# Two of eight key tiles of the attention weights transposed by DMA as f16 pairs

**Profile.** How to read it: one execution, slowest core, us unless ns; L and a number is a source line. 1 busy time by engine, 2 the same in 40 slices (tenths; PEclk the granted TensorE clock), 3 DMA queues, 4 the chain that set the end, 5 groups by cost and what they waited for, 6 DMA issues and landing times.

```text
span 547.3 us, 8040 instructions; the slowest of 8 cores (542.8 to 547.3 us)
## 1 busy us (share of the span) xinstructions
PE 523.0 (96%) x2848; PEld 407.1 (74%) x2848; DVE 396.8 (73%) x665; ACT 387.8 (71%) x683; POOL 303.8 (56%) x277
## 2 busy tenths in 40 slices
PE   0899999999999999999989999999999999999997
PEld 0678777777777777777668877777777777777775
DVE  3744877878888888888392378888877887778853
ACT  2355888888888888877223688888888888888730
POOL 1732656566666666645363154656666666655421
PEclk9999999999999999999999999999999999999999
DMA  7116323233333333300000733233333222222004
GB/s 223 38 39 173 78 58 78 61 81 86 87 80 83 84 87 82 81 3 1 0 2 0 196 74 78 61 74 76 80 78 78 58 59 59 58 59 58 1 3 152
DMA packets 22088, 38.44 MB, mean 70 GB/s; under 512 B 3488, under 2 KB 3616, under 8 KB 22048
## 3 DMA queue, kind: packets, MB, share of 16 engines
q1 hardware_dynamic: 22048, 37.92, 28.5%
HBM read 10.65 MB, written 2.10 MB: 23 GB/s over the span
## 4 chain that ended last, share of the span: by engine, by line
PE 71%; DVE 17%; ACT 6%; issue 3%; DMA 1%; POOL 1%; SPq 0%; POOLq 0%; ACTq 0%
PE ps_t L818 16%; PE ps_s L801 14%; PE ps_qk L738 11%; PE ps_pv L836 9%; DVE neg_max L614 6%; DVE probs_t_low L626 6%; PE ps_s L881 5%; PE ps_pv L842 5%; PE ps_s L777 4%; PE ps_s L749 4%; ACT probs L454 3%; DVE head_out L639 2%; ACT probs_t L465 2%; DMA raw<-weights 1%; PE ps_t L777 1%
## 5 line engine op out<-in xcount | busy, mean ns | idle before, releaser
L350 POOL TENSOR_SCALAR probs<-probs,row_inv 128x1024 f32<-128x1024 f32 x128 | 144.4, 1128 | 149.3 <-DVE row_inv L620 142.1
L454 ACT ACTIVATE probs<-ps_s,neg_max 128x1024 f32<-128x1024 f32 x128 | 143.6, 1122 | 50.0 <-DVE neg_max L614 49.0
L626 DVE TENSOR_TENSOR probs_t_low<-ps_t,probs_t 128x512 f16<-128x512 f32 x256 | 164.0, 682 | 15.2 <-ACT probs_t L465 13.8
L465 ACT ACTIVATE probs_t<-ps_t 128x512 fp32r<-128x512 f32 x256 | 139.1, 596 | 26.8 <-PE ps_t L818 26.8
L614 DVE TENSOR_REDUCE neg_max<-ps_s 128x1 f32<-128x1024 f32 x128 | 154.3, 1206 | 0.0
L801 PE MATMUL ps_s<-k_lh,q_parts 128*128 128x512 f32 x512 | 149.3, 413 | 0.0
L818 PEld LDWEIGHTS ps_t<-cst,probs 128*128 128x128 f32 x1024 | 113.6, 140 | 41.5 <-issue 20.2
L818 PE MATMUL ps_t<-cst,probs 128*128 128x128 f32 x1024 | 138.8, 277 | 3.1 <-DVE probs_t_low L626 2.3
L801 PEld LDWEIGHTS ps_s<-k_lh,q_parts 128*128 128x128 f32 x512 | 86.9, 189 | 11.5 <-ACT probs L454 0.6
L738 PE MATMUL ps_qk<-xn,wqk 128*128 128x512 f32 x336 | 94.9, 392 | 0.0
L738 PEld LDWEIGHTS ps_qk<-xn,wqk 128*128 128x128 f32 x336 | 62.9, 188 | 15.0 <-ACT qk_full L429 0.8
(11 more groups left out here) (58 smaller groups left out, 404.2 us busy)
## 6 DMA issues: line engine op xcount, KB each, us to landing
raw<-weights SPq DMA_DIRECT2D x32, 256.0 KB, 2.7
k_lh<-qk_part SPq DMA_DIRECT2D x64, 128.0 KB, 2.3
q_parts<-qk_part SPq DMA_DIRECT2D x32, 256.0 KB, 3.1
q_parts<-qk_part SPq DMA_DIRECT2D x64, 128.0 KB, 3.1
xin<-x SPq DMA_DIRECT2D x8, 256.0 KB, 8.9
out<-xin SPq DMA_DIRECT2D x8, 256.0 KB, 2.4
cst<-consts SPq DMA_DIRECT2D x1, 128.0 KB, 3.9
par<-small SPq DMA_DIRECT2D x1, 28.0 KB, 4.5
```

The costliest lines, as they stand in the source:

```text
L350: nc.gpsimd.tensor_scalar(probs[:, s, :], probs[:, s, :], row_inv[:, g % 4:g % 4 + 1], PROB_SCALE, ALU.mult, ALU.mult).then_inc(s_norm, 1)
L454: nc.scalar.activation(probs[:, g % LAG, :].rearrange("p (b n) -> p b n", b=2), ps_s[:, b:b + 2, :], ACT.Exp, bias=neg_max[:, g % 4:g % 4 ...
L465: nc.scalar.activation(probs_t[:, 4 * b:4 * b + 4, q:q + P], ps_t[:, b, :].rearrange("p (k q) -> p k q", k=4), ACT.Copy).then_inc(s_phigh, 1)
L626: nc.vector.tensor_tensor(probs_t_low[:, 4 * b:4 * b + 4, q:q + P], ps_t[:, b, :].rearrange("p (k q) -> p k q", k=4), probs_t[:, 4 * b:4 * ...
```

**Starting point.**

- Time, median of 3 runs: 547.43 us (547.11 to 548.31)
- Profiled execution, its own time: 549.03 us
- Profiled execution, span of the slowest core: 547.3 us
- TensorE matmuls busy: 523.0 us (96%)
- VectorE busy: 396.8 us (73%)
- ScalarE busy: 387.8 us (71%)
- GpSimd busy: 303.8 us (56%)
- DMA queue of the kernel's own transfers: 28.5% of 16 engines
- Chain that ended last: PE 71%, DVE 17%, ACT 6%, issue 3%

**Reference program.**

```python
# x: 8 images x 512 channels x 1024 positions, fp32
xn = group_norm(x, gn_scale, gn_bias)             # 32 groups
q, k, v = conv1x1(xn, wq, bq), conv1x1(xn, wk, bk), conv1x1(xn, wv, bv)   # 8 heads x 64 channels
attn = softmax(einsum('bhcn,bhcm->bhnm', q, k) * 64 ** -0.5)              # 1024 x 1024 per head
out = einsum('bhnm,bhcm->bhcn', attn, v)
x = x + conv1x1(out, wp, bp)
```

**Change tried.** The first `KD = 2` of the eight blocks of a row tile no longer go through TensorE. GpSimd writes them from `probs` as a pair of f16 tiles, the rounded value and the rest; SyncE issues one DMA transpose per row tile (128 rows x 512 f16, 128 KB) into `pair_t`. TensorE transposes the other six blocks, three to a PSUM bank. For the two key tiles v is kept in three bf16 parts (`v_two` holds two of them, `v_third` the third), made at the start of each layer. The subtraction for the weights' low parts moves in the loop from GpSimd to VectorE, and the rounding of the head output from GpSimd to ScalarE.

```diff
+KD = 2
+KP = QT - KD
+KB = KP // 2
+CD = P * KD
...
+        pair = sb("pair", [P, LAG, 2, CD], F16)
+        pair_t = sb("pair_t", [P, 2, 2 * KD, HALF], F16)
+        v_two = sb("v_two", [P, HEADS, KD, P], BF16)
+        v_third = sb("v_third", [P, HEADS, KD, CH], BF16)
...
+            def flip_pair(n, g):
+                sp.wait_ge(s_ptwo, G * n + g + 1)
+                k, q = g // 4, P * (g % 4)
+                if NG * n + k >= 2:
+                    sp.wait_ge(s_pv, NG * n + k - 1)
+                sp.dma_start_transpose(pair_t[:, k % 2, :, q:q + P],
+                                       pair[:, g % LAG, :, :].rearrange("p w n -> p (w n)")).then_inc(s_pair[g % 4], 16)
...
-                for i in range(2, 2 * HEADS):
-                    put_qk(n, i // 2, i % 2)
-                    if 4 * i - 4 in SPLIT_AT:
-                        after = SPLIT_AT[4 * i - 4] + RAW
-                        if n < N - 1 or after < FIRST_NEXT:
-                            next_unit(n, after)
+                for g in range(G):
+                    flip_pair(n, g)
+                    i = g // 4 + 2
+                    if g % 4 == 1 and i < 2 * HEADS:
+                        put_qk(n, i // 2, i % 2)
+                        if 4 * i - 4 in SPLIT_AT:
+                            after = SPLIT_AT[4 * i - 4] + RAW
+                            if n < N - 1 or after < FIRST_NEXT:
+                                next_unit(n, after)
...
+                def split_pair(g):
+                    s, before = g % LAG, G * n + g - LAG
+                    pool.wait_ge(s_norm, G * n + g + 1)
+                    if before >= 0:
+                        pool.wait_ge(s_pair[before % 4], 16 * (before // 4 + 1))
+                    nc.gpsimd.tensor_scalar(pair[:, s, 0, :], probs[:, s, 0:CD], 1.0, None, ALU.mult).then_inc(s_pone, 1)
+                    pool.wait_ge(s_pone, G * n + g + 1)
+                    nc.gpsimd.tensor_tensor(pair[:, s, 1, :], probs[:, s, 0:CD], pair[:, s, 0, :],
+                                            ALU.subtract).then_inc(s_ptwo, 1)
...
-                    nc.gpsimd.tensor_scalar(a_view[r, h // 2, 0, cols], head_out[r, :], 1.0, 1.0,
-                                            ALU.mult, ALU.mult).then_inc(s_ohigh, 1)
...
                         normalise(g - 1)
+                        split_pair(g - 1)
                     if g in SPLIT_OUT_AT:
-                        split_out(SPLIT_OUT_AT[g], s_norm, G * n + g)
-                    if g in SPLIT_AT and (n < N - 1 or SPLIT_AT[g] < FIRST_NEXT):
-                        weight_low(n, SPLIT_AT[g])
+                        split_out(SPLIT_OUT_AT[g], s_ptwo, G * n + g)
...
+                def out_high(k):
+                    h = k // 2
+                    r = slice(CH * (h % 2), CH * (h % 2) + CH)
+                    act.wait_ge(s_osum, NG * n + k + 1)
+                    nc.scalar.activation(a_view[r, h // 2, 0, HALF * (k % 2):HALF * (k % 2) + HALF], head_out[r, :],
+                                         ACT.Copy).then_inc(s_ohigh, 1)
...
+                    if g in SPLIT_AT and (n < N - 1 or SPLIT_AT[g] < FIRST_NEXT):
+                        weight_low(SPLIT_AT[g])
...
-                        for k in range(4):
-                            c = 4 * b + k
+                        for k in range(KB):
+                            c = KD + KB * b + k
                             last = nc.tensor.transpose(ps_t[:, b, P * k:P * k + P], probs[:, g % LAG, P * c:P * c + P],
                                                        ident)
...
-                        for kt in range(4 * b, 4 * b + 4):
+                        for kt in range(KB * b, KB * b + KB):
                             nc.tensor.matmul(ps_pv[:, :], v_view[:, h, kt, :], probs_t[:, kt, :], start=kt == 0, stop=False)
+                    for j in range(4):
+                        pe.wait_ge(s_pair[j], 16 * (NG * n + k + 1))
+                    for kt in range(KD):
+                        nc.tensor.matmul(ps_pv[:, :], v_two[:, h, kt, :], pair_t[:, k % 2, kt, :], start=False, stop=False)
                     pe.wait_ge(s_plow, 2 * G * n + 8 * k + 8)
-                    for kt in range(QT):
+                    for kt in range(KP):
                         r = slice(CH * (kt % 2), CH * (kt % 2) + CH)
-                        last = nc.tensor.matmul(ps_pv[r, :], v_short[:, h, kt, :], probs_t_low[:, kt, :], start=False,
-                                                stop=kt >= QT - 2)
+                        nc.tensor.matmul(ps_pv[r, :], v_short[:, h, kt, :], probs_t_low[:, kt, :], start=False, stop=False)
+                    for kt in range(KD):
+                        nc.tensor.matmul(ps_pv[0:CH, :], v_third[:, h, kt, :], pair_t[:, k % 2, kt, :], start=False,
+                                         stop=kt == KD - 1)
+                        last = nc.tensor.matmul(ps_pv[CH:P, :], v_two[:, h, kt, 0:CH], pair_t[:, k % 2, KD + kt, :],
+                                                start=False, stop=kt == KD - 1)
```

More of the change, by code:

```diff
@@ L90, in attention_blocks @@
         xn = sb("xn", [P, 2, CT, T], F32R)
-        va = sb("va", [P, CT + 1, 2 * T], F32R)
+        va = sb("va", [P, 3584 + HEADS * KP * P], F32R)
         qk_full = sb("qk_full", [P, HALF])
@@ L101, in attention_blocks @@
         x_norm = probs
-        probs_t = sb("probs_t", [P, QT, HALF], F32R)
-        probs_t_low = sb("probs_t_low", [P, QT, HALF], F16)
-        v_short = sb("v_short", [P, HEADS, QT, CH], BF16)
+        probs_t = sb("probs_t", [P, KP, HALF], F32R)
+        probs_t_low = sb("probs_t_low", [P, KP, HALF], F16)
+        v_short = sb("v_short", [P, HEADS, KP, CH], BF16)
+        pair = sb("pair", [P, LAG, 2, CD], F16)
+        pair_t = sb("pair_t", [P, 2, 2 * KD, HALF], F16)
+        v_two = sb("v_two", [P, HEADS, KD, P], BF16)
+        v_third = sb("v_third", [P, HEADS, KD, CH], BF16)
         head_out = sb("head_out", [P, HALF])
@@ L130, in attention_blocks @@
         ps_qk = ctx.enter_context(nc.psum_tensor("ps_qk", [P, HALF], F32))
-        v_view = va[:, 1:CT + 1, :].rearrange("p r (h t c) -> p (r h) t c", h=2, t=QT)
-        a_view = va[:, 0:CT, :].rearrange("p r (w t) -> p r w t", w=2)
+        v_view = va[:, 3584:3584 + HEADS * KP * P].rearrange("p (h t c) -> p h t c", h=HEADS, t=KP)
+        a_view = va[:, 0:8 * T].rearrange("p (r w t) -> p r w t", r=CT, w=2)
+        v_rest = probs[:, 1, :].rearrange("p (k n) -> p k n", k=2)
         s_const = sem("s_const")
@@ L166, in attention_blocks @@
         s_v = sem("s_v")
+        s_vone = sem("s_vone")
+        s_vrest = sem("s_vrest")
+        s_vtwo = sem("s_vtwo")
+        s_vthird = sem("s_vthird")
         s_vhigh = sem("s_vhigh")
@@ L173, in attention_blocks @@
         s_norm = sem("s_norm")
+        s_pone = sem("s_pone")
+        s_ptwo = sem("s_ptwo")
+        s_pair = [sem(f"s_pair{j}") for j in range(4)]
         s_trans = sem("s_trans")
@@ L323, in gn_apply @@
                     pool.wait_ge(s_trans, 2 * G * m)
+                    pool.wait_ge(s_ptwo, G * m)
                 for cols in norm_parts(ct):
@@ L351, in normalise, with v_last @@
                                             ALU.mult, ALU.mult).then_inc(s_norm, 1)
+                def split_pair(g):
[7 more added lines that the diff above has]
+                                            ALU.subtract).then_inc(s_ptwo, 1)
+                def v_last(t):
+                    pool.wait_ge(s_vtwo, KD * n + t + 1)
+                    nc.gpsimd.tensor_tensor(v_third[:, :, t, :], v_rest[:, t, :].rearrange("p (h c) -> p h c", h=HEADS),
+                                            v_two[:, :, t, CH:P], ALU.subtract).then_inc(s_vthird, 1)
                 def qk_low(i):
@@ L366, in split_out @@
                     pool.wait_ge(before, count)
-                    pool.wait_ge(s_osum, NG * n + k + 1)
-                    nc.gpsimd.tensor_scalar(a_view[r, h // 2, 0, cols], head_out[r, :], 1.0, 1.0,
-                                            ALU.mult, ALU.mult).then_inc(s_ohigh, 1)
                     pool.wait_ge(s_ohigh, NG * n + k + 1)
@@ L376, in _ @@
                 qk_low(0)
+                v_last(0)
+                v_last(1)
                 qk_low(1)
@@ L383, in _ @@
                         normalise(g - 1)
+                        split_pair(g - 1)
                     if g in SPLIT_OUT_AT:
-                        split_out(SPLIT_OUT_AT[g], s_norm, G * n + g)
-                    if g in SPLIT_AT and (n < N - 1 or SPLIT_AT[g] < FIRST_NEXT):
-                        weight_low(n, SPLIT_AT[g])
-                split_out(NG - 1, s_norm, G * n + G)
+                        split_out(SPLIT_OUT_AT[g], s_ptwo, G * n + g)
+                split_out(NG - 1, s_ptwo, G * n + G)
                 if n < N - 1:
+                    pool.wait_ge(s_wlow, units_done(n, FIRST_NEXT))
                     for ct in range(CT - 1):
@@ L440, in qk_high, with v_one, v_next @@
```

(73 more changed lines are left out.)

**Predicted.** TensorE was taken to set the pace in the loop of row tiles: 547.4 - 26.3 = 521.1 us from its lighter work, then 521 + 5 for the layers' ends = 526 us, range 516 to 572.

**Effect.** Run time went up by 18.5%.

| | before | changed |
|---|---|---|
| Time, median | 547.87 us | 648.0 us (647.11 to 652.52, 4 runs) |
| Ratio to before | | 1.1845 (95% interval 1.1814 to 1.1877) |
| Profiled execution, own time / span | 549.03 / 547.3 us | 648.67 / 646.9 us |

The change makes the kernel 18% slower, 100 us, where 526 us were forecast.

The account below looks back on a forecast made before the run.

Parts of the forecast that it names:

- GpSimd gets 0.95 us more per row tile, tight, but it fits: Row-tile loop: making the f16 pair costs GpSimd about 0.31 + 0.64 us per row tile, leaving it roughly 90% busy.
- The queue: Strongest way to slower: transposed transfers share the q and k copies' queue; 3.5 us each gives 578 us; chance of slower 0.33.
- TensorE loses 26 us, all on the path: Row-tile loop: 256 fewer transposes save 34.7 us, 64 added half-width products cost 8.4 us; TensorE's net saving shortens the kernel.
- VectorE and ScalarE take on about as much as they lose: Row-tile loop: both engines lose columns of the transposed tiles, about as much as they take on; no time given.
- 2 to 3 us more at each layer's end: Each layer's end: making, issuing, moving and awaiting the last pair adds 2 to 3 us per layer, an estimate.

**Why the prediction was wrong.**

The forecast was 526 us, from 26 us less work for TensorE and 5 us more at the ends of the layers; measured were 648.0 us. The main cause is two costs, each shown by a run that took it away: the order of the transfers, and GpSimd's work on the pair. The order in which SyncE issues its transfers cost 60.6 us: with the q and k copies ahead of the pair's transfer the kernel took 587.4 us. GpSimd's work on the pair cost 41.0 us more: with its two instructions cut to 2 columns as well (the two key tiles' weights left out) it took 546.4 us, where the kernel before took 548.0 us in the same comparison. 548.0 - 1.6 + 41.0 + 60.6 = 648.0. So two steps failed: the size of GpSimd's work on the pair, and the cost of the new transfer in the queue, which the forecast sought in how long the transfer takes and which lay in what stands behind it.

Point by point:

- "GpSimd gets 0.95 us more per row tile, tight, but it fits": wrong. It was 1.53 us, 0.854 for the f16 copy, taken for 0.31, and 0.676 for the subtraction, taken for 0.64, with about 0.08 us between instructions. One row tile of GpSimd's own work is 1.16 + 0.85 + 0.68 us, a quarter of two instructions of 1.27 us, and the gaps, some 3.6 us, above the 3.26 us of a step in the kernel before. With the queue's order mended the loop ran at just that pace, 3.66 us. The mis-sized term is the f16 copy, scaled by columns from a copy of 64 rows to fp32r. The new instruction differs from that one in its output type, in its rows (128) and in having one operation in place of two, and the old rate did not carry over. Which of the three makes it slow, no run separates.
- The queue. The prediction named it as the way to slower and priced it by how long a transposed transfer takes: with 3.5 us each, 578 us, a time outside its own range of 516 to 572. That price was wrong in kind: the transfer landed in 2.5 us, and with each one replaced by a plain one of 0.5 KB the kernel still took 639.9 us. What cost was the order. The k and q copies of the next head were put behind a transfer that waits for GpSimd's pair, ready 2.9 us later than they are, and that takes 1.2 us to issue; TensorE stood still 14 times for 4.4 us on average (62.1 us between 60 and 600 us), 5.3 us at most. The diff showed that order, and the prediction did not follow the copies through it.
- What a stall brings with it: GpSimd idled in its turn, 73.2 us between 60 and 600 us behind the reciprocal, so the stall did not hide in the slack of the engine that sets the pace, and the granted TensorE clock fell to 0.50 in it, so that four score matmuls took 2.05 us instead of 1.17. Over the profiled execution the mean clock of the cores was 0.936 to 0.946, and 0.990 to 0.999 with the copies first. The 60.6 us hold the loss by the clock too; no run separates the two. TensorE's busy time, 534.0 us against 516.4 with the copies first for the same instructions, puts it at up to 17.6 us, an estimate.
- "TensorE loses 26 us, all on the path": wrong in both halves. In the run that took both costs away its busy time fell by 16.3 us. The transposes in groups of six cost 110.6/768 = 0.144 us each, not 0.136, which is 6.5 us. The wide products with the pair cost 19.2/64 = 0.30 us against 0.247, so all 256 wide products took 49.0 + 19.2 = 68.2 us, not 63.3. The half-width products took 27.5 us for 192 and 19.5 us for the 128 of the pair, two side by side: 47.0 us against 33.7, so 13.3 us more and not 8.4. (Groups overlap where they meet, so these do not add up to the 16.3 us.) And 13.9 us came back as idle time, most of it ahead of the transposes, which waited 13.6 us for VectorE's low parts, 2.3 us in the kernel before.
- "VectorE and ScalarE take on about as much as they lose": right as a sum (384.8 us and 387.7 us busy, against 396.8 and 387.8), wrong as a reason. The two moved instructions stand in the chain from the exponential to the low parts, where each is waited for. Put alone on the kernel before they made it 565.3 us, 17.4 us slower. In the kernel with both costs removed the transposes waited 13.6 us for VectorE's low parts, and 0.8 us with the moves undone there. That the moves ate TensorE's gain is argued from this and not shown, for with the moves undone that kernel took 565.2 us, held up by a new wait of its own, three pairs behind a weight load that waited for GpSimd (30.2 us ahead of the products with the pair, against 4.8).
- "2 to 3 us more at each layer's end", a term with no row behind it: wrong by size. From the start of the last normalising to the end of the span it was 24.5 us before (522.8 to 547.3) and 24.7 us in the kernel with both costs removed (520.2 to 544.9), which still waits for its last pair. Between the layers, from the start of the first one's last normalising to the start of the second one's first, it was 59.3 and 58.6 us.
- The prediction looked in the right places, GpSimd's work on the pair and the queue, and had the size wrong at the first and the mechanism at the second. Nor was the expected gain there to be lost: with both costs removed the stretch of the two loops took as long as before, 469.3 us from the first to the last normalising (50.9 to 520.2), against 469.4 (53.4 to 522.8).

**What to carry to other kernels.**

Write down, for each transfer that one engine issues in turn with others, what it waits for and who waits for it, and put a new transfer behind those that are ready earlier: here one place in the order was worth 60.6 us of 648. Size a new instruction from a row of the same form on the same engine (output type, rows, number of operations); where there is none, give the load of the engine that it brings near full as a range. Work taken from the busiest engine is a gain only as long as the chain through the others is not longer than what is left. So look at where in that chain a moved instruction stands, and not only at sums of busy time: here two moved instructions cost 17.4 us while the engines that took them were 71% and 73% busy.

**What the runs showed of the hardware.**

The durations on GpSimd are rough, as the profile gives them.

- GpSimd's copy of 256 columns from fp32 to f16 took 849 ns in the median, and of 2 columns 250 ns on average: by these two, an estimate, about 2.4 ns per column. Its normalising of 1024 columns, fp32 to fp32, with two factors, took 1.12 us in the median, about 1.1 ns per column, and its copy of 512 columns of 64 rows to fp32r 0.62 us.
- A DMA transpose of 128 rows x 512 f16 (128 KB, four blocks of 128 x 128) took SyncE 1.18 us to issue, and 2.5 us from issue to landing, beside k copies whose landing times stayed at 2.3 us (the 256 KB loads of weights landed in 2.7 us before and in 3.0 to 3.6 us in the kernels with these transposes, but in 3.2 us without them too). The 128 transposes added 69,632 packets of under 512 B (73,120 against 3,488 in the kernel before), 544 each. The queue's share rose from 28.5% to 39.3%, in a longer span. The Trainium skill, page "VectorE: DVE Perf Modes", section "The three transpose paths", has 1309 ns for one 128 x 128 block of bf16 by DMA. The trace has four blocks of f16 in one transfer, and a quarter of its landing time is 0.63 us, less than half of that figure; the measurement decides here.
